# The last pair's recurrence one group later, the y transposes after the down product, and the down product's high parts ahead of its low parts

### What is the reference?

```python
x = x + tanh(g_xattn[0]) * conv_mixer(ctx, ctx, layernorm(x))       # layer 0
x = x + tanh(g_ffn[0])   * moe_64_experts_top6(layernorm(x))
x = x + tanh(g_xattn[1]) * wkv(time_decay, time_first, k=layernorm(x), v=ctx)   # layer 1
x = x + tanh(g_ffn[1])   * moe_8_experts_top2(layernorm(x))

# wkv: a recurrence over the positions, per channel
#   y_t = (e1 * aa + e2 * v_t) / (e1 * bb + e2)
# moe: for every expert h = silu(x @ w_gate) * (x @ w_up), times its weight of the routing, then h @ w_down
```

### What was edited?

The last pair's recurrence gets a table of its own: kT, the exponentials and the product with the values, both scans come one group later; the reciprocals, the division and the addition of y stay in their groups. In every recurrence the y transposes are issued after the down product of their group instead of before it. In every down product the matmuls on the high part of h come first for both sequences, then the wait for the low part and the matmuls on it.

```diff
-WKV1 = {"scan_b": 1, "scan_a": 2, "inv0": 4, "inv1": 4, "divided": 6, "y": 6, "stats2": 6}
+WKV1 = {"kT": 0, "values": 1, "scan_b": 1, "scan_a": 2, "inv0": 4, "inv1": 4, "divided": 6, "y": 6, "stats2": 6}
+WKV1_LAST = {"kT": 1, "values": 2, "scan_b": 2, "scan_a": 3, "inv0": 4, "inv1": 4, "divided": 6, "y": 6}
...
 def recurrence(m):
-    return WKV0 if m < NPAIR else WKV1
+    return WKV0 if m < NPAIR else WKV1 if m == NPAIR else WKV1_LAST
...
                 if m < STEPS - 1 and g == at["norm"]:
                     xT_low(m + 1)
-                if 0 <= p < NPAIR and g == 1:
+                if 0 <= p < NPAIR and g == rec["values"]:
                     with_values(p)
...
-                if 0 <= p < NPAIR and g == 0:
+                if 0 <= p < NPAIR and g == rec["kT"]:
                     ek_of(p)
...
-                parts = [(hT_hi, j, w) for j in range(blocks) for w in (w0_hi, w0_lo)] + \
-                    [(hT_lo, j, w0_hi) for j in range(blocks)]
-                for i in range(TB):
-                    dst = DN[:, i, 0:C]
-                    for k, (h, j, w) in enumerate(parts):
-                        if k == 2 * blocks and i == 0 and q <= QN - LAG:
-                            pe.wait_ge(hT_lo_ok, q + 1)
...
+                for k, h in enumerate((hT_hi, hT_lo)):
+                    if k == 1 and q <= QN - LAG:
+                        pe.wait_ge(hT_lo_ok, q + 1)
...
+                    parts = [(j, w) for j in range(blocks) for w in ((w0_hi, w0_lo), (w0_hi,))[k]]
+                    for i in range(TB):
+                        for j, w in parts:
...
+                        if k == 1:
+                            mm.then_inc(down_ps, 1)
...
-                    if 0 <= p < NPAIR and g == 0:
+                    if 0 <= p < NPAIR and g == rec["kT"]:
                         kT(p)
...
-                    if 0 <= p < NPAIR and g == QS[m + 1] - QS[m] - 1:
-                        yT(p)
                 if q >= LAG:
                     down(q - LAG)
+                if q < QN and 0 <= p < NPAIR and g == QS[m + 1] - QS[m] - 1:
+                    yT(p)
```

More of the change, by code:

```diff
@@ L137 @@
 LAYER1 = {"stats": 0, "norm": 2, "logits": 3, "best": 4, "chosen": 4, "places": 5, "weights": 9, "gT": 6}
-WKV0 = {"scan_b": 1, "scan_a": 2, "inv0": 3, "inv1": 6, "divided": 7, "y": 8, "stats2": 7}
-WKV1 = {"scan_b": 1, "scan_a": 2, "inv0": 4, "inv1": 4, "divided": 6, "y": 6, "stats2": 6}
+WKV0 = {"kT": 0, "values": 1, "scan_b": 1, "scan_a": 2, "inv0": 3, "inv1": 6, "divided": 7, "y": 8, "stats2": 7}
+WKV1 = {"kT": 0, "values": 1, "scan_b": 1, "scan_a": 2, "inv0": 4, "inv1": 4, "divided": 6, "y": 6, "stats2": 6}
+WKV1_LAST = {"kT": 1, "values": 2, "scan_b": 2, "scan_a": 3, "inv0": 4, "inv1": 4, "divided": 6, "y": 6}
 def routing(m):
@@ L722, in _ @@
                     continue
-                p, at = m - 2, routing(m)
+                p, at, rec = m - 2, routing(m), recurrence(m)
                 if m < STEPS - 1 and g == at["norm"]:
@@ L887, in down @@
                 blocks = 1 if merged(n, g) else 2
-                parts = [(hT_hi, j, w) for j in range(blocks) for w in (w0_hi, w0_lo)] + \
-                    [(hT_lo, j, w0_hi) for j in range(blocks)]
-                for i in range(TB):
-                    dst = DN[:, i, 0:C]
-                    for k, (h, j, w) in enumerate(parts):
-                        if k == 2 * blocks and i == 0 and q <= QN - LAG:
-                            pe.wait_ge(hT_lo_ok, q + 1)
[L895 to L900, removed]
+                for k, h in enumerate((hT_hi, hT_lo)):
+                    if k == 1 and q <= QN - LAG:
+                        pe.wait_ge(hT_lo_ok, q + 1)
+                    if k == 1 and q > QN - LAG:
+                        pe.wait_ge(low_last_ok, q - (QN - LAG))
+                    parts = [(j, w) for j in range(blocks) for w in ((w0_hi, w0_lo), (w0_hi,))[k]]
+                    for i in range(TB):
+                        for j, w in parts:
+                            at = down_at(n, g, j)
+                            mm = pe.matmul(DN[:, i, 0:C], h[0:rows, q % 2, j, i * P:(i + 1) * P], w[0:rows, at:at + C],
+                                           start=(g == 0 and k == 0 and (j, w) == parts[0]),
+                                           stop=(g == last and k == 1 and (j, w) == parts[-1]))
+                        if k == 1:
+                            mm.then_inc(down_ps, 1)
             def kT(p):
```

### Where does the old version spend its time?

One profiled execution on the slowest core, in us unless ns is written; L12 is line 12 of the kernel. 1 busy time (PEld: TensorE's weight loads), 2 busy tenths in 40 slices (PEclk: granted clock), 3 DMA queues, 4 the chain that ended last, 5 costly groups with the idle time before them and its releaser, 6 DMA issues.

```text
span 370.0 us, 6833 instructions
## 1 busy us (share of the span) xinstructions
PE 336.4 (91%) x2500; PEld 308.1 (83%) x2500; DVE 228.2 (62%) x451; ACT 164.9 (45%) x276; POOL 226.7 (61%) x219
## 2 busy tenths in 40 slices
PE   0599995799699999999999999998599999999997
PEld 0444443798699999999999999997599999999996
DVE  4599998472842285698769665669337842442344
ACT  1267000436125635872395547762575326432322
POOL 2499997866866536883666775997378434233220
PEclk9999998699699999999999999999899999999999
DMA  6895200603403120312036563120102031123200
GB/s 175 292 430 223 57 3 0 227 8 116 115 7 115 58 59 9 113 47 68 3 94 196 176 211 89 34 82 16 57 17 61 12 103 57 30 56 72 61 28 30
DMA packets 24992, 33.37 MB, mean 90 GB/s; under 512 B 3904, under 2 KB 22272, under 8 KB 24448
## 3 DMA queue, kind: packets, MB, share of 16 engines
q1 hardware_dynamic: 24960, 32.94, 28.8%
HBM read 31.56 MB, written 1.37 MB: 89 GB/s over the span
## 4 chain that ended last, share of the span: by engine, by line
PE 72%; DVE 14%; issue 5%; DMA 3%; ACT 3%; POOL 1%; DVEq 0%; POOLq 0%; ACTq 0%
PE U L864 36%; PE DN L898 20%; PE U L776 4%; PE U L780 4%; PE U L778 4%; PE M L749 3%; DVE eq L1086 2%; PE M L817 2%; DMA taps_with_d<-padded 2%; DVE sil L1125 1%; DVE ek L1188 1%; DMA tz<-taps_with_d 1%; DVE sc L1062 1%; DVE i L1078 1%; DVE xs L1140 1%
## 5 line engine op out<-in xcount | busy, mean ns | idle before, releaser
L864 PE MATMUL U<-xT_hi,w_hi 128*128 128x256 f32 x488 | 129.8, 287 | 0.4 <-DVE av L1136 0.4
L864 PE MATMUL U<-xT_hi,w_lo 128*128 128x256 f32 x488 | 129.0, 285 | 0.0
L531 POOL TENSOR_TENSOR hT_lo<-av,hT_hi 128x512 fp32r<-128x512 f32 x55 | 75.4, 1371 | 60.6 <-ACT hT_hi L699 60.3
L864 PE MATMUL U<-xT_lo,w_hi 128*128 128x256 f32 x488 | 99.2, 285 | 0.0
L864 PEld LDWEIGHTS U<-xT_hi,w_hi 128*128 128x128 f32 x488 | 93.9, 192 | 1.1 <-DVE av L1136 0.5
L864 PEld LDWEIGHTS U<-xT_hi,w_lo 128*128 128x128 f32 x488 | 93.6, 192 | 0.0
L864 PEld LDWEIGHTS U<-xT_lo,w_hi 128*128 128x128 f32 x488 | 76.6, 192 | 0.0
L699 ACT ACTIVATE hT_hi<-av 128x512 fp32r<-128x512 f32 x60 | 37.9, 632 | 76.9 <-PE DN L898 76.8
L1125 DVE TENSOR_TENSOR sil<-G,U 128x512 f32<-128x512 f32 x44 | 30.0, 682 | 61.0 <-PE U L864 60.9
L898 PE MATMUL DN<-w_hi,hT_hi 128*128 128x256 f32 (+1 forms) x248 | 66.7, 291 | 0.9 <-DVE xs L1140 0.8
L898 PE MATMUL DN<-w_lo,hT_hi 128*128 128x256 f32 (+1 forms) x248 | 64.3, 281 | 0.0
(11 more groups left out here) (136 smaller groups left out, 453.1 us busy)
## 6 DMA issues: line engine op xcount, KB each, us to landing
G<-gate_rows SPq DMA_DIRECT2D x136, 64.0 KB, 2.0
w_raw<-in_w SPq DMA_DIRECT2D x4, 1600.0 KB, 16.1
w_raw<-in_w SPq DMA_DIRECT2D x10, 512.0 KB, 4.1
tz<-taps_with_d SPq DMA_DIRECT2D x4, 512.0 KB, 5.6
G<-gate_rows SPq DMA_DIRECT2D x16, 128.0 KB, 3.0
xs<-in_x SPq DMA_DIRECT2D x2, 512.0 KB, 5.1
cr<-in_ctx_rev SPq DMA_DIRECT2D x2, 512.0 KB, 5.8
ct<-in_ctx_t SPq DMA_DIRECT2D x4, 256.0 KB, 4.8
```

The costliest lines, as they stand in the source:

```text
L531: pool.tensor_tensor(hT_lo[:, q % 2], av[:, q % AVR], hT_hi[:, q % 2].bitcast(F32), ALU.subtract).then_inc(hT_lo_ok, 1)
L864: mm = pe.matmul(dst, w[:, col + t * step:col + t * step + P], xp[:, n % 2, t, :], start=(i == 0), stop=(i == len(parts) - 1))
```

### What were the times without the change?

| | |
|---|---|
| median of 3 runs | 372.77 us (372.73 to 373.17) |
| the profiled execution, its own time | 371.8 us |
| its span in the profile | 370.0 us |
| TensorE busy (matmul) | 336.4 us, 91% |
| VectorE busy | 228.2 us, 62% |
| ScalarE busy | 164.9 us, 45% |
| GpSimd busy | 226.7 us, 61% |
| granted TensorE clock, mean of the span | 0.97 |
| granted TensorE clock, 245 to 270 us | 0.93 |

### What was expected?

TensorE was taken to bound the kernel from 100 us on; 1.2 us for the later maximum of the logits plus 1.1 us for the restart gave +2.3 us, 375.1 us, range 371.3 to 376.9.

### Faster or slower?

The kernel now needs 0.54% more time.

| | before | changed |
|---|---|---|
| median | 372.46 us (371.73 to 373.17, 10 runs) | 374.64 us (372.94 to 375.77, 10 runs) |
| ratio | | 1.0054, 95% interval 1.0036 to 1.0073 |
| the profiled execution, its span | 371.8, 370.0 us | 375.8, 374.1 us |
| TensorE busy (matmul) | 336.4 us | 337.1 us |
| TensorE instructions | 2500 | 2500 |

What follows compares the result with a forecast made beforehand.

Steps and rivals of the forecast that it cites:

- main term: The last recurrence moved one group on, estimated to cost 1.2 us of the 2.3 us sum.
- The wait of 4.0 us of the last kT for xn2: Start of second layer's second pair: TensorE's longest wait from 100 us on, filled by one more down and up product.
- The later recurrence: Maximum of the logits, at 283.91 before, comes 0.6 to 1.8 us later, middle 1.2; GpSimd's product stands behind xT_lo.
- ScalarE, VectorE and GpSimd set the pace: From the last pair's xn2, near 265.4 instead of 264.52, these three engines and not TensorE set the pace.
- The 11.5 us from that maximum to the next addition: From the logits' maximum to the addition of 295.45: a chain on ScalarE and VectorE, left alone by the change.
- The y transposes come about 0.9 us later: They follow a down product waiting for the addition of 256.33 to 257.07; they, queued vector work and xn2 come 0.9 us later.
- The wait moves on: TensorE, early by then, stands some 4 us before the down product that needs the addition of 295.45.
- the restart at the lower pace: After that wait of some 4 us TensorE starts again at the lower pace, costing +1.1 us.
- The high parts in front: In the down products, putting high parts first removes no matmul and ends no wait of size.

### Why was the prediction right in its sum and wrong in its main term?

The forecast was +2.3 us (375.1 us); measured were +2.2 (374.64 us). The main cause, however, was named wrongly. The loss is the y transposes behind the down product: moved alone they made the kernel 2.8 us slower (375.32 us), and with them alone put back in front the changed kernel took 371.37 us, 1.1 us less than before the change. The last recurrence one group later, which the forecast made the main term of the loss, is a gain: moved alone it gave 370.69 us, 1.8 us faster. That the sum came out is luck.

- **The wait of 4.0 us of the last kT for xn2 is filled by one more down and one more up product.** Right: the changed kernel has no wait there. A new one of 1.5 us stands at the next transposes.
- **The later recurrence brings the maximum of the logits 0.6 to 1.8 us later, +1.2.** This step failed. Counted from the preceding addition of the down products the maximum comes after 27.6 us before, after 26.9 us in the changed kernel, and after 24.8 us with the recurrence moved alone. The product with the values does stand behind xT_lo, and VectorE does wait 2.3 us for it (1.8 before). But the scan of the values and the sum after it, two instructions of 3.8 us together, stood ahead of the maximum before; the forecast did not see that in the new group they stand behind it in VectorE's program. There they run while ScalarE makes the exponentials, loads its tables (1.28 us each) and makes the next activation. Before, VectorE stood idle for 2.3 us at that place, waiting for an up product of TensorE, which came late by the 4.0 us wait and the low clock after it (granted 0.55 from 266 to 269 us). So the filled wait is part of the gain as well; how much each gives is not shown.
- **ScalarE, VectorE and GpSimd set the pace from xn2 on.** Right: in the changed kernel the chain that ended last has no row of TensorE between xn2 at 270.16 us and the next addition of the down products at 298.81; before, TensorE held it from 265.67 to 286.25.
- **The 11.5 us from that maximum to the next addition are left alone.** Nearly: 12.1 us, though the scan and the sum now lie inside it.
- **The y transposes come about 0.9 us later, and xn2 with them.** The mechanism is right, the size holds only at the full clock. Counted from the addition of the down products, the addition of y comes 2.5 us later (4.6 us against 2.1) and xn2 2.1 us later. The down product in front of the transposes took 2.83 us, at a granted clock of 0.51 behind an unbroken wait of 3.0 us, and the transposes 0.83. In the changed kernel with memory of its own for the input of the y transposes, the same down product and transposes took 1.60 and 0.45 us behind a wait of 2.3 us; the addition of y came 0.9 us later, as forecast, and xn2 0.5.
- **What the forecast left out: the earlier pairs.** It read the y transposes only where TensorE stood waiting. The recurrences of the first two pairs showed no such wait, and yet the changed kernel lost 0.76 and 0.69 us there (from one addition of the down products to the next), mostly because the next pair's xn2 overwrites the memory that the y transposes read. Before, ScalarE waited 1.4 us for that, off TensorE's path; with the transposes moved, 4.3 us in two places. With memory of their own for the transposes' input that wait vanished and the two stretches fell by 0.41 and 0.73 us in the trace; the time of that kernel, 374.03 us, is not told apart from the changed kernel's. Behind the last pair's down product the transposes stand on the path as well, 0.44 us, where before they filled part of a wait: 0.46 us lost.
- **The wait moves on, to some 4 us at the next down product that needs an addition, and the restart at the lower pace costs +1.1.** The wait is there, 3.1 us. The restart is not a cost of this change: the down product after it took 1.65 us, as before. With the recurrence moved alone it took 2.73 us in the profiled execution, with a granted clock of 0.53. The price is real, but was paid in some of the profiled executions only.
- **The high parts in front end no wait of size.** Right: alone 372.84 us, ratio 1.0012 (0.9995 to 1.0029).

So the forecast had +1.2 us where a gain of 1.8 stood, +1.1 us for a restart that did not cost, and it counted the y transposes as 0.9 us inside the +1.2, where they cost about 3. These errors all but cancelled. The three parts measured alone add up to 2.8 - 1.8 + 0.4 = +1.4 us; that the whole is +2.2 lies within their intervals. What was not settled is how the 3.3 us of the y transposes divide among the pairs: in the kernel with them alone moved, one profiled execution lost 0.76, 0.67, 1.03 and 0.38 us at the four, but with only those of step 4 put back the changed kernel took 374.25 us, which is not told apart from the changed kernel.

### What carries over to other kernels?

Before an operation is moved behind another on one engine, look at who waits for it on the other engines, in every step where the move applies, and at who may overwrite its input; a wait that costs nothing now (here 1.4 us on ScalarE) can grow until it holds up what comes next. When work is moved on an engine that runs in order, write down its instructions of the new place in sequence: work that falls behind the instruction that others wait for can be a gain, and work that falls ahead of it a loss. Undo the parts of a bundled change one at a time: here one part costs 2.8 us, one gains 1.8, and the sum hid both. A forecast that meets the time has not thereby met the cause.

### What did the runs show of the hardware?

TensorE's clock behind a wait was not the same from execution to execution, at waits of much the same length. Twelve matmuls of a down product in a run without a pause took 1.41 us at the full clock (granted 1.00, 2.4 GHz). Behind an unbroken wait of 3.0 to 3.1 us they took 2.83 us and, later in the same execution, 1.65 us. Behind waits of 2.3 and 0.2 us, with four transposes between the two, they took 2.73 us in one kernel (granted 0.53, so 1.2 GHz for most of it) and 1.65 us in another with the same order at that place. Together with the product or the transposes behind it, each such restart at the low clock made a profiled execution about 1.5 to 1.6 us longer. The ten runs of the changed kernel spread over 2.8 us and those of before over 1.4; that the clock makes this difference is not shown. The mean granted clock of the ten runs does not follow their times: 0.976 in the slowest (375.77 us), 0.981 in the fastest (372.94 us), 0.967 in one of 373.83 us. Only one execution of each kernel has a trace.
